# Weighed values turned and scaled in pairs of groups, and one rotation of the queries and keys moved by a slot, in a four-layer attention and feed-forward kernel

## The edit

The weighed values of a pair of groups now share one tile for each of `pv`, `pvT` and `recip`, with the group as an axis, and there is one such tile instead of two of half the size. VectorE turns and inverts both groups of pair `(G - 3) // 2` at once, in odd slots from slot 3 on; GpSimd scales both in one operation there. ScalarE's copy of a group from PSUM to `pv` waits until the whole earlier pair is turned. The three rotation operations for the first half of an even unit, issued in odd units, move from slot 3 to slot 2.

```diff
+def pair_complete(G):
+    return (G - 3) // 2 if G >= 3 and G % 2 == 1 else None
...
-            w.pv = put("pv", [P, SEQ], F32)
-            w.pvT = put("pvT", [P, SEQ // 32, 32], F32)
+            w.pv = put("pv", [P, 2, SEQ], F32, n=1)[0]
+            w.pvT = put("pvT", [P, 2, SEQ // 32, 32], F32, n=1)[0]
...
-            w.recip = put("recip", [P, SEQ // 32], F32)
+            w.recip = put("recip", [P, 2, SEQ // 32], F32, n=1)[0]
...
                 if G >= 2:
-                    act.wait_ge(*values_turned.at(*next_of(r, G - 2)))
-                nc.scalar.activation(A[l].pv[gi % 2][:], B.tensor(key)[:, 0:SEQ], copy).then_inc(B.empties(key), 1)
+                    ll, qq = pair(r, (G - 2) // 2)
+                    act.wait_ge(*values_turned.at(ll, qq + 1))
+                nc.scalar.activation(A[l].pv[:, gi % 2, :], B.tensor(key)[:, 0:SEQ], copy).then_inc(B.empties(key), 1)
...
-            def turn_values(r, G):
-
-                l, gi = group(r, G)
-                dve.wait_ge(*B.emptied(("PV", l, gi)))
-                if G >= 2:
-                    dve.wait_ge(*ctx_scaled.at(*next_of(r, G - 2)))
-                v.transpose(A[l].pvT[gi % 2][:].rearrange("p b r -> p (b r)"), A[l].pv[gi % 2][:]).then_inc(values_turned.sem, 1)
-                dve.wait_ge(*values_turned.at(l, gi + 1))
-                v.reciprocal(A[l].recip[gi % 2][:], A[l].pvT[gi % 2][:, :, HD]).then_inc(rs_ready.sem, 1)
+            def turn_values(r, q):
+
+                l, qi = pair(r, q)
+                for gi in (2 * qi, 2 * qi + 1):
+                    dve.wait_ge(*B.emptied(("PV", l, gi)))
+                if q >= 1:
+                    ll, qq = pair(r, q - 1)
+                    dve.wait_ge(*ctx_scaled.at(ll, qq + 1))
+                v.transpose(A[l].pvT[:].rearrange("p g b r -> p (g b r)"),
+                            A[l].pv[:].rearrange("p g q -> p (g q)")).then_inc(values_turned.sem, 1)
+                dve.wait_ge(*values_turned.at(l, qi + 1))
+                v.reciprocal(A[l].recip[:], A[l].pvT[:, :, :, HD]).then_inc(rs_ready.sem, 1)
...
-                if G >= 2:
-                    turn_values(r, G - 2)
+                if pair_complete(G) is not None:
+                    turn_values(r, pair_complete(G))
...
-                if g == 3 and U + 3 < RUN and ROPE[unit(r, U + 3)[0]]:
+                if g == 3 - U % 2 and U + 3 < RUN and ROPE[unit(r, U + 3)[0]]:
                     rope(*unit(r, U + 3), 0)
...
-                pool.wait_ge(*rs_ready.at(l, gi + 1))
-                gp.tensor_tensor(A[l].scaled[q % 2][:, :, HD * (G % 2):HD * (G % 2 + 1)], A[l].pvT[gi % 2][:, :, 0:HD],
-                                 A[l].recip[gi % 2][:].unsqueeze(2).to_broadcast([P, SEQ // 32, HD]),
+                pool.wait_ge(*rs_ready.at(l, qi + 1))
+                gp.tensor_tensor(A[l].scaled[q % 2][:].rearrange("p b (g d) -> p g b d", g=2), A[l].pvT[:, :, :, 0:HD],
+                                 A[l].recip[:].unsqueeze(3).to_broadcast([P, 2, SEQ // 32, HD]),
                                  ALU.mult).then_inc(ctx_scaled.sem, 1)
```

More of the change, by code:

```diff
@@ L549, in program @@
         wo_low = mark("wo_low", [KC, 0, KC, KC])
-        ctx_scaled = mark("context_scaled", [8 * SEQS] * 4)
-        values_turned = mark("weighed_values_turned", [8 * SEQS] * 4)
+        ctx_scaled = mark("context_scaled", [4 * SEQS] * 4)
+        values_turned = mark("weighed_values_turned", [4 * SEQS] * 4)
         ctx_turned = mark("context_turned", [4 * SEQS] * 4)
@@ L562, in program @@
         causal_cut = mark("causal_cut", [64, 0, 64, 64])
-        rs_ready = mark("reciprocal_ready", [8 * SEQS] * 4)
+        rs_ready = mark("reciprocal_ready", [4 * SEQS] * 4)
         x_done = mark("x_updated", [TILES] * 4)
@@ L593, in key_slot @@
             return A[l].key_step * (g // 2) if GQA[l] else 2 * g + pl
-        def next_of(r, G):
-            l, gi = group(r, G)
-            return l, gi + 1
         def pair(r, q):
@@ L1780, in ffn2 @@
                 C = 2 * HC2
-                turn_values(0, last - 1)
                 turn_context(0, last // 2 - 1)
-                turn_values(0, last)
+                turn_values(0, last // 2)
                 scale_weights(CHUNKS2_EARLY + 1)
@@ L1830, in ffn3 @@
                 last = RUN * GROUPS - 1
-                turn_values(1, last - 1)
                 for e in range(CHUNKS3_EARLY, 2 * HC3):
@@ L1834, in ffn3 @@
                     if e == CHUNKS3_EARLY:
-                        turn_values(1, last)
                         turn_context(1, last // 2 - 1)
+                        turn_values(1, last // 2)
                     if e == CHUNKS3_EARLY + 1:
@@ L1923, in turn_context @@
                     dve.wait_ge(*B.filled(("O", ll, qq // 4, 1)))
-                dve.wait_ge(*ctx_scaled.at(l, 2 * qi + 2))
+                dve.wait_ge(*ctx_scaled.at(l, qi + 1))
                 v.transpose(ctx_whole[r][:, q % RING, :], A[l].scaled[q % 2][:].rearrange("p b r -> p (b r)")).then_inc(ctx_turned.sem, 1)
@@ L2073, in set_pads, with scale_context @@
                         gp.memset(A[l + 1].Vflat[i][:, 2 * A[l + 1].vh * CELL:], 0.0).then_inc(pads.sem, 1)
-            def scale_context(r, G):
-                l, gi = group(r, G)
-                q = G // 2
+            def scale_context(r, q):
+                l, qi = pair(r, q)
                 if q >= 2:
@@ L2120, in slot @@
                     cut_future(r, G)
-                if G >= 2:
-                    scale_context(r, G - 2)
+                if pair_complete(G) is not None:
+                    scale_context(r, pair_complete(G))
                 if r == 0 and (U, g) == (6, 0):
@@ L2150, in ffn2 @@
                 C = 2 * HC2
-                scale_context(0, RUN * GROUPS - 2)
-                scale_context(0, RUN * GROUPS - 1)
+                scale_context(0, RUN * GROUPS // 2 - 1)
                 for e in range(3, C):
@@ L2168, in ffn3 @@
             def ffn3():
-                scale_context(1, RUN * GROUPS - 2)
                 for e in range(CHUNKS3_EARLY, 2 * HC3):
@@ L2173, in ffn3 @@
                     if e == CHUNKS3_EARLY:
-                        scale_context(1, RUN * GROUPS - 1)
+                        scale_context(1, RUN * GROUPS // 2 - 1)
                     if e == CHUNKS3_EARLY + 1:
```

## What the kernel has to compute

```python
xn = _layernorm(x, axis=-1)
s = _L2_attn_ref(xn, L2_attn_Wq, L2_attn_Wk, L2_attn_Wv, L2_attn_Wo)
g = _silu(_L2_ffn_ref(xn, L2_ffn_w1, L2_ffn_w1_scale, L2_ffn_w3, L2_ffn_w3_scale, L2_ffn_w2, L2_ffn_w2_scale))
x = x + s * g
...
# attention (layers 0, 2, 3: causal, rotated, 8 key heads; layer 1: neither, 32 key heads)
attn = jax.nn.softmax(scores, axis=-1)
ctx = jnp.einsum('bhqk,bhkd->bhqd', attn, v_h)
ctx = ctx.transpose(0, 2, 1, 3).reshape(b, t, D_OUT)
return ctx @ Wo
```

## The kernel as it stood

| | before |
|---|---|
| median of 3 runs | 1235.07 us |
| profiled execution | 1238.74 us, span 1237.0 us |
| TensorE (PE) busy | 1147.3 us, 93% of the span |
| VectorE (DVE) busy | 795.3 us, 64% |
| ScalarE (ACT) busy | 654.5 us, 53% |
| GpSimd (POOL) busy | 489.9 us, 40% |
| chain that ended last | PE 68%, DVE 18%, ACT 7%, issue 5%, DMA 2%, POOL 1% |

### One profiled run, no edit

The page is one execution under the profiler, slowest core; times in us unless marked ns, Lnnn a source line. Parts: engine busy times, 40 slices in busy tenths (PEclk is TensorE's granted clock), DMA queues, the critical chain, the costliest instruction groups (busy, mean ns, idle before and its releaser), DMA issues.

```text
span 1237.0 us, 22316 instructions
## 1 busy us (share of the span) xinstructions
PE 1147.3 (93%) x8476; PEld 845.3 (68%) x8476; DVE 795.3 (64%) x1274; ACT 654.5 (53%) x1167; POOL 489.9 (40%) x690
## 2 busy tenths in 40 slices
PE   5999999999999999879999999999999999998997
PEld 4788877765656555545688788777667667676665
DVE  7843468776776655595644466535778887875545
ACT  3433358675465554565332333416867666776654
POOL 0000127464321111023555544522855455656552
PEclk8999989999999999999999999998999999999899
DMA  7000010020000100001233322211000100000001
GB/s 273 1 1 1 1 36 3 7 108 2 2 2 1 39 1 1 28 27 53 77 128 103 102 77 77 77 61 36 19 3 2 44 2 21 18 28 23 2 1 69
DMA packets 15260, 48.06 MB, mean 39 GB/s; under 512 B 2858, under 2 KB 6959, under 8 KB 14388
## 3 DMA queue, kind: packets, MB, share of 16 engines
q1 hardware_dynamic: 15156, 46.63, 11.2%
HBM read 44.00 MB, written 2.10 MB: 37 GB/s over the span
## 4 chain that ended last, share of the span: by engine, by line
PE 68%; DVE 18%; ACT 7%; issue 5%; DMA 2%; POOL 1%; DVEq 0%; ACTq 0%; SPq 0%
PE bank L678 18%; PE bank L811 14%; PE bank L711 9%; PE bank L939 8%; DVE negmax L1888 6%; PE bank L914 5%; PE bank L894 3%; PE bank L862 3%; ACT probs L1427 2%; PE bank L828 2%; DMA W_lo_whole<-in_w 1%; PE bank L871 1%; PE bank L629 1%; PE bank L842 1%; DVE W_lo_whole L1656 1%
## 5 line engine op out<-in xcount | busy, mean ns | idle before, releaser
L1888 DVE TENSOR_REDUCE negmax<-bank 128x4 f32<-128x1024 f32 (+1 forms) x256 | 250.0, 1015 | 93.1 <-PE bank L871 72.9
L1427 ACT ACTIVATE probs<-bank 128x1024 f32<-128x1024 f32 (+1 forms) x256 | 218.6, 868 | 57.6 <-PE bank L894 55.2
L2113 POOL TENSOR_SCALAR_AFFINE_SELECT probs<-probs 128x512 f32<-128x512 f32 x192 | 125.0, 661 | 186.2 <-ACT probs L1427 185.9
L2034 POOL TENSOR_TENSOR W_lo<-W_lo_whole,W_hi 128x512 fp32r<-128x512 f32 x84 | 117.5, 1427 | 100.7 <-ACT W_hi L1164 100.7
L2082 POOL TENSOR_TENSOR scaled<-pvT,recip 128x128 f32<-128x128 f32 x128 | 58.8, 459 | 226.1 <-DVE recip L1916 222.5
L894 PE MATMUL bank<-qT,kT 64*128 64x256 f32 (+1 forms) x640 | 113.5, 384 | 14.6 <-ACT qT L1407 4.6
L914 PE MATMUL bank<-probs,V 128*32 128x256 f32 (+1 forms) x2048 | 117.8, 348 | 6.3 <-DVE negmax L1888 3.9
L862 PE MATMUL bank<-kT,qT 64*128 64x256 f32 (+1 forms) x1024 | 102.7, 297 | 13.5 <-DVE xT_lo L1537 4.0
L1164 ACT ACTIVATE W_hi<-W_lo_whole 128x1536 fp32r<-128x1536 f32 x28 | 41.7, 1489 | 130.4 <-DVE W_lo_whole L1656 130.4
L1437 ACT ACTIVATE pv<-bank 128x256 f32<-128x256 f32 x128 | 49.5, 387 | 106.8 <-PE bank L914 106.1
L862 PEld LDWEIGHTS bank<-kT,qT 64*128 64x128 f32 x1024 | 80.2, 190 | 26.5 <-issue 12.3
(11 more groups left out here) (210 smaller groups left out, 2611.3 us busy)
## 6 DMA issues: line engine op xcount, KB each, us to landing
W_lo_whole<-in_w SPq DMA_DIRECT2D x28, 768.0 KB, 4.2
Wqkv_lo_whole<-in_Wqkv SPq DMA_DIRECT2D x6, 768.0 KB, 6.4
Wo_lo_whole<-in_Wo SPq DMA_DIRECT2D x4, 1024.0 KB, 4.8
Wqkv<-in_Wqkv SPq DMA_DIRECT2D x2, 1536.0 KB, 7.2
Wdown_whole<-in_Wd SPq DMA_DIRECT2D x1, 2816.0 KB, 14.4
x<-in_x SPq DMA_DIRECT2D x4, 512.0 KB, 6.1
out<-x SPq DMA_DIRECT2D x8, 256.0 KB, 2.0
V_lo_whole<-in_V SPq DMA_DIRECT2D x1, 1408.0 KB, 6.2
```

Of the source, the lines that this page charges most:

```text
L1427: nc.scalar.activation(A[l].probs[gi % 2][kb][:, :, q0 - kb * A[l].probs1:].rearrange("p (b h) q -> p b h q", b=2), B.tensor(key)[:, :, 0: ...
L1888: v.tensor_reduce(A[l].negmax[u % 2][:, qb, :].rearrange("p (b h) -> p b h", b=2)[:, :, 2 * g:2 * g + 2], B.tensor(key)[:, :, 0:2 * nk].re ...
L2034: ins = gp.tensor_tensor(lo, whole, hi.bitcast(F32), ALU.subtract)
L2113: gp.affine_select(out=blk, in_=blk, compare_op=ALU.is_ge, fill=0.0, base=0, pattern=[[0, 4], [1, P]], channel_multiplier=-1).then_inc(cau ...
```

## Timing with the edit

The edit hardly moved the run time (-0.44%).

The changed kernel takes 1230.89 us (median of 15 runs, 1228.14 to 1234.07) against 1236.81 us for the kernel before (15 runs in the same comparison, 1233.0 to 1242.89): a ratio of 0.9956, 95% interval 0.9944 to 0.9968, so about 5.4 us less. The profiled execution took 1230.12 us, its span was 1228.4 us; TensorE was busy for 1138.8 us, VectorE for 784.3, ScalarE for 653.4 and GpSimd for 477.6 us.

What follows compares the result with a forecast made beforehand. TensorE was taken to set the pace; of about 23 us saved on VectorE, most falls into idle time and some 4 us of TensorE's waits go: 1235 - 4 = 1231 us, range 1222 to 1241 us.

Steps and rivals of the forecast that it cites:

- TensorE sets the pace, and VectorE counts only where a slot overfills it: Where the change acts, TensorE is busy 138.35 of 150 us, VectorE 120.07; VectorE's time counts only when TensorE must wait.
- The size of what is removed: VectorE's turn and inversion of a pair: 0.91 us instead of 1.27 us, about 23 us saved over 64 pairs.
- Where the gain comes from: fixed cost removed: Most of VectorE's saved 23 us falls into its idle time; some 4 us of TensorE's waits for VectorE go.
- The moved rotation: Three VectorE operations leave slot 3 of odd units for a slot that no longer turns values; no time given.
- Nothing else moves: Besides some 4 us of TensorE's waits for VectorE, no time was expected to change: 1235 - 4 = 1231 us.
- The way to a slower end: ScalarE's copies waiting for the one tile: Even groups' copies wait for the pair's turn: 0.25 us in 62 slots, 15.5 us, 1250 us; slower by over 1%: 0.08.

## Afterwards

### Why the prediction was right in its time and wrong in its reason

The change cut the time by about 5.4 us (ratio 0.9956, 0.9944 to 0.9968; 1230.89 us), where 4 us and 1231 us were forecast. A unit, half of the heads of one sequence, is worked in four slots, 0 to 3, one for each group of four heads. **The main cause is the three rotation operations on VectorE moved from slot 3 to slot 2 of odd units**: that one line alone, with nothing paired, gave a ratio of 0.9966 (0.9952 to 0.9981), while the pairing without it gave 0.9991 (0.9973 to 1.0009). That the forecast time was met is in good part luck.

- *TensorE sets the pace, and VectorE counts only where a slot overfills it.* Right. VectorE's work on the pairs fell by 20.5 us, and the time by 5.4 us; saving that work without moving the rotation brought nothing clear of noise (0.9991).
- *The size of what is removed.* Nearly right: a pair was put at 0.91 us and takes 0.954 us. The turn came as estimated (0.70 us); the inversion of 16 columns takes 254 ns, not 0.21 us, so 20.5 us were saved, not 23. The slope of the turn is (700 - 433) / 256 = 1.04 ns per column. The Trainium skill, Vector Engine (DVE) Microarchitecture Reference, section "5.2 Measured stream behaviour on trn2", gives 1.0417 ns per column for VectorE's built-in one- and two-source operations. The turn agrees with its 1.04 ns; the inversion does not, with 50 ns for 8 more columns.
- *Where the gain comes from: fixed cost removed.* This is the step that failed. The 4 us were to come out of TensorE's waits for VectorE, of which two were named; these went from 3.9 to 3.3 us (maxima, at the weighing) and stayed at 3.6 us (turned maxima, at the scores). With the rotation moved and the pair still in odd slots, but turned and inverted as two halves at the old cost, the ratio was 0.9967 (0.9952 to 0.9981): 0.0033 of the 0.0044 without any of VectorE's fixed cost saved. What remains between that and the whole change, 0.0011 or 1.4 us, is the fixed cost's share, with intervals that overlap; the traces show 1.65 us in 13 units of layers 2 and 3 (270.31 against 268.66 us).
- *The moved rotation.* It was described and given no price, though it is the main term. Before, VectorE was idle for 0.75 us in slot 2 of an odd unit (the one ahead of unit 6 of layer 2) and then worked without a break for 14.3 us over slots 3, 0 and 1, so that in slot 1 of the even unit TensorE waited 0.7 us for maxima before it could turn `xn`. Work put into that idle time shortened the run of work behind it; that the same operations also took less time (10.68 against 11.55 us of VectorE in that stretch) is a part of it whose cause is not shown. Over the whole span, the weight loads for turning `xn`, the normalised input, waited 4.5 us for maxima before, 1.9 us with the rotation moved and 5.0 us with the pairing alone. The move took 1.06 us off unit 6 of layer 2 and 2.09 us off 13 units of layers 2 and 3.
- *Nothing else moves.* Wrong twice, in opposite ways. In layer 1, without rotations, the pairing gains because even slots no longer turn the weighed values ahead of work that TensorE waits for: units 0 to 3 went from 131.38 to 130.58 us, and unit 4 takes 36.50 us paired, whole or in halves, against 37.87 us with the rotation alone (two waits of TensorE for VectorE fell there, from 1.6 to 0.8 us and from 0.8 to 0.3 us). In the other layers it costs about 0.35 us in odd units (20.49 to 20.84 us in unit 7 of layer 2), where the turn and the scaling of a whole pair hold up the stack of keys that GpSimd makes behind them: a new wait of TensorE, 2.5 us in five places. Making the key stack ahead of the scaling removed that wait, and a wait for the maxima rose from 1.3 to 3.4 us in its place, with the odd units only 0.02 to 0.08 us shorter: two engines were equally late there. That kernel took 1228.23 us, 2.7 us less than the changed one, over six runs; where it gains, if it does, is not found.
- *The way to a slower end: ScalarE's copies waiting for the one tile.* It did not come about. The copies waited 3.0 us in five places, and TensorE's wait for them at the scores stayed as it was (1.6 us before and after).

So the time was met for the most part by terms that were not in the sum: the move of the rotation, and a pairing whose gain in one layer its cost in the others nearly cancels. By the stretches at full clock the change gives 0.3 us in layer 0's two units, 0.8 us in four units of layer 1, 1.37 us in a fifth (against the rotation alone) and 0.6 us in the last three (68.44 to 67.81 us), and 1.35 us in 13 units of layers 2 and 3, about 4.4 us in all. The rest of the 5.4 us is not attributed; the changed kernel's mean granted clock over its runs is a little higher (0.9909 against 0.9895), and a part can be that.

### What to carry to other kernels

Where one engine is busy for 80% of a stage and another sets the pace, look for the stretch in which the busy one has no idle time, and for the idle time just ahead of it: moving a few operations across that edge can be worth more than making many operations cheaper. Test the parts of a change one by one, even when the sum comes out as forecast. And when a wait vanishes and its stretch gets no shorter, look in the same slot for the engine that was second.

### What was not expected of the hardware

**The clock falls in other places from profile to profile.** The 28 runs of the kernel before have mean granted clocks from 0.985 to 0.995. In the profiled execution of the kernel before, TensorE ran at half clock in a stretch of layer 1 where no other of the six profiles did (stretch, its length, busy time of PE, PEld, DVE, ACT and POOL, then the granted clock, DMA share and GB/s):

```profile
470.00:487.00 17.00, 15.00 (x113) 10.01 (x112) 11.10 (x20) 9.20 (x16) 3.23 (x5) 1.00 0.00 1
487.00:490.40 3.40, 3.40 (x5) 1.33 (x5) 2.04 (x4) 1.94 (x3) 1.18 (x3) 0.50 0.00 0
```

Ahead of it TensorE had been busy for 15.00 of 17 us, with a wait of 1.61 us just before. With only the rotation moved (nothing paired) TensorE's idle time in that unit of layer 1 is the same, 4.38 us against 4.37 us, with the same wait of 1.6 us, and it kept its full clock:

```profile
475.00:486.00 11.00, 8.96 (x75) 5.93 (x74) 10.08 (x17) 8.30 (x14) 2.83 (x4) 1.00 0.01 1
486.00:490.00 4.00, 4.00 (x16) 2.68 (x15) 0.59 (x3) 1.36 (x3) 1.77 (x3) 1.00 0.00 0
```

So that wait alone does not bring the fall about, and a difference of some us between two single profiles need not come from the kernels. Over the span the mean granted clock was 0.985 in the profile of before and 0.994 in that of after, and the profiled spans differ by 8.6 us where the ratio of the timed runs gives 5.4. The rows show the two levels, 0.50 and 1.00; the Trainium skill, TensorE: Matmul & The Clock Gate, section "What's actually happening", names them as 1.2 and 2.4 GHz; the rows agree in that one is half of the other.

**An inversion is dear per column.** 8 more columns cost it 50 ns, 6.3 ns each, six times the 1.04 ns of a turn; of its 204 ns for 8 columns, I estimate by the same 6.3 ns, about 50 are the columns.
